# Eight-core Swin blocks and non-local attention: the constant products of TensorE are taken out

## The chip, the cores and the metric

One Trainium2 chip, all 8 cores, one launch. Every core works on its own 4 of the 32 images and never speaks to another. The metric is the device time of the slowest core in microseconds, the median of three runs.

## The reference

Two layers run one after the other. First, on tokens of 32 channels, a layer normalisation and two window-attention blocks (8x8 windows, 8 heads of 4 channels, a relative position bias, the second block shifted by 4 with a mask), each followed by an MLP. Then a non-local attention over all 1024 tokens of an image:

```python
t = layernorm(x.reshape(B, Cc, H * W).transpose(0, 2, 1), pe_g, pe_b)
for i, shift in enumerate((0, SHIFT)):
    qkv = layernorm(t) in windows @ qw + qb
    attn = softmax(q * SCALE @ k.T + bias (+ mask))
    t = t + (attn @ v) @ pw + pb
    t = t + gelu(layernorm(t) @ f1w + f1b) @ f2w + f2b
# second layer, xf: (image, 32 channels, 1024 tokens)
f = softmax(xf.T @ xf)                 # 1024 x 1024 per image
out = Wz @ (f @ (xf.T @ Wg.T + bg)).T + bz + x
```

## The kernel before, in words

The four images of a core lie on the 128 partitions, 32 channels each, and the 1024 tokens in two halves of 512 columns. Each engine has one program, written out in order by hand; semaphores join them, and nothing is reordered by a scheduler. So TensorE's products stand in the order of the code, and a product waits for its own semaphore and holds up all behind it.

The stages are these.

- **Start** (0 to 25 us). Constants, weights and the image halves are loaded. TensorE centres the tokens (`centred`, line 314), sums squares (`variances`, line 323), applies the centring again in another layout (`centred_aligned`, line 381) and folds the gains into the weights (`level_tensor`, line 1067; `fold_tensor`, lines 1008 and 1016).
- **First block** (25 to 93 us), 8 units of window pairs in `att_tensor`. For a unit TensorE makes scores for the maxima (line 576), VectorE reduces them, TensorE makes the scores for the exponential (lines 586, 592, 598), ScalarE takes the exponential, TensorE sums with it (612) and projects (628). The norms of the second half of the tokens run in pairs (lines 346 and 359).
- **Between the blocks** (93 to 120 us). The MLP of one half (`expand`, line 444; `contract`, line 460) and the first unit of the second block are woven together, by the callback `second_half`.
- **Second block** (to 178 us), then the last MLP half and the start of the non-local layer (178 to 194 us).
- **Non-local layer** (194 us to the end). `max_scores` and `exp_scores` make 128 products of 512 columns (line 1191). Twelve `max_scores` run ahead of the first `exp_scores`: from step `AHEAD` (4) to step `LEAD` (16) VectorE's maxima (line 1297) go with them alone. From step 16 on every step has one of each.

`keep_clock(bank, n)` makes n products of the 128x128 constant `centre` with itself into a bank of PSUM that nobody reads. No semaphore is raised by them and nobody waits for them. A product of 32-bit floats is two matmul instructions and two weight loads in the trace, so the 40 products called are 80 rows of line 386.

Of the kernel before, what the change touches and what calls it, by code (L numbers as in the profile page):

```python
# [13 lines left out]
P = 128  # L14
# [127 lines left out]
def build(nc, x, consts, spans, weights, places, biases, out):  # L142
    ctx = ExitStack()
    with ctx:
# [6 lines left out]
        ps = ctx.enter_context(nc.psum_tensor("ps", [P, 8, HALF], F32))  # L151
# [6 lines left out]
        def const(name):  # L158
            return cst[:, spans[name][0]:spans[name][1]]

        ident, centre = const("ident"), const("centre")
# [116 lines left out]
        def after(eng, signal, count):  # L278

            if count > 0:  # L280
                eng.wait_ge(signal, count)
# [98 lines left out]

            nc.tensor.matmul(aligned(h), centre, half_cols(xa, h), start=True, stop=True).then_inc(s_al[h], 1)  # L381

        def keep_clock(bank, n):

            for _ in range(n):
                nc.tensor.matmul(ps[:, bank, 0:P], centre, centre, start=True, stop=True)  # L386

        def squares(act, n, h):
            act.wait_ge(s_cen[h], n + 1)
            nc.scalar.activation(sq[:, h].rearrange("p (i t) -> p i t", i=QUAD), centres, ACT.Square).then_inc(s_sq[h], 1)  # L390
# [146 lines left out]
        def att_tensor(pe, u0, n, mlp, ahead, src):  # L537
            blk = u0 // n
# [171 lines left out]
            else:  # L710
                contract(pe, blk, 0)
            project(end - 1, 1, end)
            if blk == 0:
                keep_clock(3, 2)

        def att_scalar(act, u0, n, mlp, ahead):
            blk = u0 // n
# [448 lines left out]
        LEAD = 16  # L1166
# [11 lines left out]
        AHEAD = QUEUED  # L1178

        def block_and_half(m):  # L1180

            s = m % (2 * BLOCKS)
            return (s % QUEUED, s // QUEUED) if m < BLOCKS else (s // 2, s % 2)
# [17 lines left out]
        def nl_tensor(pe):  # L1201
            def max_scores(m):
                i, s = divmod(m, 2 * BLOCKS)
                if s == 0:
                    pe.wait_ge(n_ops[i], OPERANDS)

                if m in (AHEAD, BLOCKS):
                    for signal in n_first:
                        pe.wait_ge(signal, 1 + m // BLOCKS)
                after(pe, n_red, m - 2)  # L1210
                scores(ps[:, m % 3, :], lop[0:P - 1], rop[0:P - 1], i, *block_and_half(m)).then_inc(n_mx, 1)

            def max_scores_ahead(m):
                max_scores(m)

            def max_rows(u):
                pe.wait_ge(n_m8, u + 1)

                after(pe, n_cr, u)
                after(pe, n_gv, (u + 1) // 2)  # L1220
                after(pe, n_nd, u - 2)
                nc.tensor.transpose(pm, m8[:, u % 2, :], ident).then_inc(n_mt, 1)

            def values(i):

                pe.wait_ge(n_cr, 2 * i + 1)
                for m in range(BLOCKS):
                    mm = nc.tensor.matmul(pg[:, m, :], lop[:, i, m * P:(m + 1) * P], gw[:], start=True, stop=True)
                mm.then_inc(n_g, 1)

            def exp_scores(e):
                u, nb = divmod(e, BLOCKS)
                if nb == 0:
                    pe.wait_ge(n_c[u], 16)
                after(pe, n_exp, e - 2)
                scores(ps[:, 3 + e % 3, :], lop, rop, u // 2, nb, u % 2).then_inc(n_s, 1)

            def sums(u, q):
                pe.wait_ge(n_exp, BLOCKS * u + QUEUED * (q + 1))
                if q == 0:  # L1240
                    pe.wait_ge(n_gv, u // 2 + 1)
                    after(pe, n_y, u)
                for s in range(QUEUED):
                    nb = QUEUED * q + s
                    mm = nc.tensor.matmul(py[C * s:C * s + C, :], gv[:, u // 2 % 2, nb, :], e3[:, nb, :],  # L1245
                                          start=(q == 0), stop=(q == 1))
                mm.then_inc(n_pv, 1)

            def finish(u):

                pe.wait_ge(n_y, u + 1)

                if u % 2 == 0:
                    pe.wait_ge(n_gv, min(u // 2 + 2, IMGS))
                pe.wait_ge(n_cr, min(u + 3, PARTS))
                after(pe, n_nd, u)
                for o, w in ((pnum, v("wz")), (pden, const("den"))):
                    for q in range(QUAD):
                        mm = nc.tensor.matmul(o[C * q:C * q + C, :], w, ys[:, u % 2, q * P:(q + 1) * P],
                                              start=True, stop=True)  # L1260
                mm.then_inc(n_z, 1)

            def rest():
                for step in range(STEPS):
                    e = step - LEAD
                    if AHEAD <= step < SCORES:
                        max_scores(step)
                    if AHEAD <= step < LEAD:
                        keep_clock(3, 1)
                    if 0 <= e < SCORES:  # L1270
                        exp_scores(e)
                    if (q := one_of(e - SUMS_LAG - QUEUED + 1, QUEUED, 2 * PARTS)) is not None:
                        sums(q // 2, q % 2)
                    if (u := one_of(step - ROWS_AT, BLOCKS, PARTS)) is not None:
                        max_rows(u)
                    if (i := one_of(step - VALUES_AT, 2 * BLOCKS, IMGS)) is not None:
                        values(i)
                    if (u := one_of(e - FINISH_AT, BLOCKS, PARTS)) is not None:
                        finish(u)

            return max_scores_ahead, rest
# [251 lines left out]
        @block.tensor  # L1533
        def _(pe):
            pe.wait_ge(s_const, CONST_LOADED)
            keep_clock(1, 2)
            pe.wait_ge(s_x[0], 16)
            centred(pe, 0, 0, xa)
            keep_clock(1, 1)
            variances(pe, 0, 0)  # L1540
            centred_aligned(pe, 0)
            pe.wait_ge(s_x[1], 16)
            pe.wait_ge(s_ln[0], 1)
            centred(pe, 0, 1, xa)
            level_tensor(pe)
            pe.wait_ge(s_aff[0], 1)
            pe.wait_ge(s_sq[1], 1)
            centred(pe, 1, 0, xa)
            pe.wait_ge(s_rest, 16)
            fold_tensor(0)  # L1550
            variances(pe, 1, 0)
            fold_tensor(1)
            pe.wait_ge(s_ln[0], 2)
            variances(pe, 0, 1)
            pe.wait_ge(s_fold, 2)
            centred_aligned(pe, 1)
            pe.wait_ge(s_level, 2)
            pe.wait_ge(s_wset, 1)

            def first_scores(step):  # L1560
                if step == 0:
                    pe.wait_ge(s_aff[1], 1)
                    pe.wait_ge(s_ln[1], 1)
                    centred(pe, 1, 1, xa)
                    for blk in range(2):
                        fold_values(pe, blk)
                    keep_clock(2, 2)
                    pe.wait_ge(s_onehot, 1)
                elif step == 1:
                    variances(pe, 1, 1)  # L1570
                else:
                    pe.wait_ge(s_ind, 1)
                    pe.wait_ge(s_bst, 1)
                    pe.wait_ge(s_ln[1], 2)

            att_tensor(pe, 0, UNITS0, 2, first_scores, xa)

            pe.wait_ge(a_res, UNITS0)
            pe.wait_ge(s_ln[0], 4)
            centred(pe, 2, 1, xa)  # L1580
            pe.wait_ge(s_wset, 2)

            def second_half(step):
                if step == 0:
                    variances(pe, 2, 1)
                    keep_clock(1, 4)
                elif step == 1:
                    pe.wait_ge(s_ln[1], 3)
                    expand(pe, 0, 1)
                else:  # L1590
                    keep_clock(1, 3)
                    pe.wait_ge(a_mxx, UNITS0 + 1)
                    contract(pe, 0, 1)
                    pe.wait_ge(s_bst, 2)

            att_tensor(pe, UNITS0, UNITS0, 4, second_half, xb)
            pe.wait_ge(a_res, 2 * UNITS0)
            centred(pe, 4, 1, xb)
            keep_clock(0, 1)
            variances(pe, 4, 1)  # L1600
            keep_clock(0, 3)
            pe.wait_ge(s_ln[1], 5)
            expand(pe, 1, 1)
            pe.wait_ge(n_zero, 2 * IMGS)
            pe.wait_ge(s_gw, 1)
            max_scores_ahead, rest = nl_tensor(pe)
            for m in range(AHEAD - 1):
                max_scores_ahead(m)
            contract(pe, 1, 1)
            max_scores_ahead(AHEAD - 1)  # L1610
            keep_clock(3, 10)
            rest()

        @block.scalar
# [118 lines left out]
```

## Time and profile before

| what | us |
|---|---|
| median of three runs | 264.18 (264.0 to 264.87) |
| the profiled execution | 266.11 |
| its slowest core, first to last instruction | 264.3 |
| its other cores | 259.1 to 262.2 |

The profile is of that one execution, on core 0, its slowest. Times of rows are counted from the core's first instruction. In rows of a timeline the first number is the start, the second how long the merged group took; both are microseconds.

### The profile page before, as it was taken

What the parts mean: (1) busy time and instruction counts of PE and PEld (TensorE: products, weight loads), DVE (VectorE), ACT (ScalarE), POOL (GpSimd) and SP (SyncE); (2) the same over time, 40 slices, a digit from 0 to 9 for tenths busy, and PEclk for the clock granted to TensorE, in tenths of its full rate; (3) what the DMA queues carried; (4) which work ended last, traced back from release to release, by engine and by line L of the source; (5) the groups of instructions that cost most, each with busy time, mean ns of one, the idle gap of its engine ahead of it and who ended that gap; (6) DMA issues with size and microseconds to landing.
All of it is one profiled execution on the core that took longest, in us unless ns stands there. A gap on an engine that the chain in (4) does not pass through costs nothing.

```text
span 264.3 us, 8315 instructions; the slowest of 8 cores (259.1 to 264.3 us)
## 1 busy us (share of the span) xinstructions
PE 230.6 (87%) x3320; PEld 140.8 (53%) x3320; DVE 159.7 (60%) x317; ACT 174.8 (66%) x420; POOL 103.4 (39%) x141
## 2 busy tenths in 40 slices
PE   2978998999989876989999998986689999999881
PEld 1455565666645453456677655643277465655330
DVE  2137698877645348365767773424399878787312
ACT  1464677788778759646878776854323787777870
POOL 4323476766466151519888854210000001111120
PEclk9999999999999979979999999997599999999999
DMA  6428000000005100000003300001145500101001
GB/s 147 144 73 206 20 5 2 4 2 0 4 2 137 26 2 2 0 2 1 4 2 82 82 5 2 2 2 48 36 108 127 135 10 16 26 15 23 18 10 22
DMA packets 7622, 10.30 MB, mean 39 GB/s; under 512 B 1920, under 2 KB 4128, under 8 KB 7584
## 3 DMA queue, kind: packets, MB, share of 16 engines
q1 hardware_dynamic: 7136, 8.98, 14.2%
q10 hardware_dynamic: 448, 0.79, 1.0%
q8 instruction: 27, 0.44, 0.7%
q14 instruction: 11, 0.09, 0.1%
HBM read 2.80 MB, written 0.52 MB: 13 GB/s over the span
## 4 chain that ended last, share of the span: by engine, by line
PE 73%; DVE 11%; ACT 4%; issue 4%; DMA 3%; POOL 2%; SPq 1%; POOLq 0%; DVEq 0%; ACTq 0%
PE ps L1191 13%; PE ps L592 6%; PE ps L586 6%; PE ps L1245 6%; PE ps L576 6%; PE ps L612 5%; PE ps L598 5%; DVE mneg L863 3%; PE ps L618 3%; PE ps L460 2%; PE ps L628 2%; PE ps L550 2%; PE ps L594 2%; DMA cst<-shape_constants 2%; PE ps L381 2%
## 5 line engine op out<-in xcount | busy, mean ns | idle before, releaser
L950 POOL TENSOR_TENSOR kbx<-k,cst 64x1024 fp32r<-64x1024 f32 x30 | 57.1, 1904 | 38.4 <-ACT k L731 28.0
L863 DVE TENSOR_REDUCE mneg<-ps 128x8 f32<-128x512 f32 x64 | 42.5, 688 | 22.0 <-PE ps L576 21.2
L1297 DVE TENSOR_REDUCE m<-ps 128x1 f32<-128x512 f32 x64 | 39.9, 676 | 12.8 <-PE ps L1191 12.6
L1191 PE MATMUL ps<-rop,lop 127*128 127x512 f32 (+1 forms) x128 | 41.3, 437 | 3.8 <-DMA rop<-lo 2.2
L745 ACT ACTIVATE ex<-ps 128x512 f32<-128x512 f32 x64 | 34.6, 601 | 9.3 <-PE ps L598 8.0
L1372 ACT ACTIVATE ex<-ps 128x512 f32<-128x512 f32 x64 | 34.7, 604 | 5.6 <-PE ps L1191 5.5
L1386 POOL TENSOR_TENSOR tmp<-nd,rcp 128x128 f32<-128x128 f32 x7 | 3.2, 460 | 75.1 <-DVE rcp L1313 75.1
L1191 PEld LDWEIGHTS ps<-rop,lop 127*128 127x128 f32 (+1 forms) x128 | 22.3, 193 | 17.3 <-issue 5.7
L576 PE MATMUL ps<-kbx,qm 128*128 128x512 f32 x64 | 26.3, 458 | 5.4 <-DVE mneg L863 4.1
L592 PE MATMUL ps<-bst,keyhot 128*128 128x512 f32 x64 | 27.3, 427 | 0.0
L598 PE MATMUL ps<-mxx,ind 128*128 128x512 f32 x64 | 25.2, 393 | 0.0
L855 DVE SCALAR_TENSOR_TENSOR qx<-ps,folds,cst 128x512 f32<-128x512 f32 x32 | 22.4, 743 | 1.6 <-ACT k L731 1.5
L739 ACT ACTIVATE qm<-q 32x128 fp32r<-32x128 f32 x64 | 19.6, 306 | 0.8
L592 PEld LDWEIGHTS ps<-bst,keyhot 128*128 128x128 f32 x64 | 12.0, 188 | 15.1 <-issue 13.1
L386 PE MATMUL ps<-cst 128*128 128x128 f32 x80 | 15.4, 321 | 5.3 <-DMA cst<-shape_constants 5.3
L586 PE MATMUL ps<-qx,k 32*64 32x512 f32 x256 | 19.4, 666 | 0.0
L612 PE MATMUL ps<-ex,vx 128*32 128x64 f32 x1024 | 18.0, 223 | 1.6 <-ACT lden L769 0.6
L612 PEld LDWEIGHTS ps<-ex,vx 128*32 128x32 f32 x1024 | 15.6, 111 | 6.1 <-issue 4.8
L576 PEld LDWEIGHTS ps<-kbx,qm 128*128 128x128 f32 x64 | 11.9, 196 | 11.3 <-issue 8.9
L1245 PE MATMUL ps<-ex,gv 128*32 128x512 f32 x128 | 17.1, 604 | 0.8 <-ACT ex L1372 0.7
L959 POOL TENSOR_TENSOR ots<-nd,rden 128x256 f32<-128x256 f32 x14 | 10.3, 737 | 17.8 <-ACT rden L772 17.1
L386 PEld LDWEIGHTS ps<-cst 128*128 128x128 f32 x80 | 13.5, 222 | 7.1 <-DMA cst<-shape_constants 5.3
(133 smaller groups left out, 354.9 us busy)
## 6 DMA issues: line engine op xcount, KB each, us to landing
kbx<-byr SPq DMA_DIRECT2D x4, 256.0 KB, 3.6
kbx<-bmq SPq DMA_DIRECT2D x4, 256.0 KB, 4.3
kbx<-bmq SPq DMA_DIRECT2D x8, 128.0 KB, 3.3
lop<-hi SPq DMA_DIRECT2D x6, 128.0 KB, 2.3
rop<-hi SPq DMA_DIRECT2D x6, 128.0 KB, 2.4
xa<-x_dram ACTq DMA_DIRECT2D x2, 256.0 KB, 6.2
byk<-biases_dram SPq DMA_DIRECT2D x4, 128.0 KB, 6.7
xq<-xb SPq DMA_DIRECT2D x32, 16.0 KB, 1.8
```

The lines of the kernel that those rows point to most:

```text
L576: nc.tensor.matmul(ps[:, 2 + at % 2, :], qm[:, b, t].rearrange("p j n -> p (j n)"), kbx[:, b, t].rearrange("p h m -> p (h m)"), start=True ...
L586: nc.tensor.matmul(ps[WTOK * w:WTOK * w + WTOK, EXP_BANKS[i], :], k32[r, b, w], qx[r, b, w].rearrange("p h n -> p (h n)"), start=True, sto ...
L592: nc.tensor.matmul(o, keyhot[:], bst[:, blk], start=False, stop=False)
L598: nc.tensor.matmul(o, ind[:, i], mxx[:, b].rearrange("p h n -> p (h n)"), start=False, stop=True).then_inc(a_s, 1)
L612: mm = nc.tensor.matmul(po[32 * g:32 * g + 32, WTOK * i:WTOK * i + WTOK], vx[:, b, i, h, :], ex[:, b, i, WTOK * h:WTOK * h + WTOK], start= ...
L745: nc.scalar.activation(ex[:, b, i, :], ps[:, EXP_BANKS[i], :], ACT.Exp).then_inc(a_exp, 1)
L863: nc.vector.tensor_reduce(mneg[:, b, NH * t:NH * t + NH], ps[:, 2 + at % 2, :].rearrange("p (h m) -> p h m", h=NH), AX_X, ALU.max, negate= ...
L950: nc.gpsimd.tensor_tensor(pairs(kbx, b, a)[r], k32[r, b].unsqueeze(2).broadcast_to([64, 2, NH, WTOK]), head8[r].unsqueeze(1).unsqueeze(3). ...
L1191: return nc.tensor.matmul(out, lhs[:, i, nb * P:(nb + 1) * P], rhs[:, i, h * HALF:(h + 1) * HALF], start=True, stop=True)
L1245: mm = nc.tensor.matmul(py[C * s:C * s + C, :], gv[:, u // 2 % 2, nb, :], e3[:, nb, :], start=(q == 0), stop=(q == 1))
L1297: nc.vector.tensor_reduce(m16[:, i % 2, nb, half:half + 1], ps[:, m % 3, :], AX_X, ALU.max).then_inc(n_red, 1)
L1372: nc.scalar.activation(e3[:, e % BLOCKS, :], ps[:, 3 + e % 3, :], ACT.Exp).then_inc(n_exp, 1)
```

## The change

Every call of `keep_clock` goes, and the function with it: 2 products ahead of the first `centred`, 1 ahead of the first `variances`, 2 in `first_scores`, 2 at the end of the first block, 4 and 3 in `second_half`, 1 and 3 about the last `variances`, 10 ahead of `rest()`, and 1 in each of the 12 steps from 4 to 15 of the non-local layer. Nothing else is touched: no wait, no order, no buffer.

```diff
-        def keep_clock(bank, n):
-
-            for _ in range(n):
-                nc.tensor.matmul(ps[:, bank, 0:P], centre, centre, start=True, stop=True)
...
             project(end - 1, 1, end)
-            if blk == 0:
-                keep_clock(3, 2)
...
                     if AHEAD <= step < SCORES:
                         max_scores(step)
-                    if AHEAD <= step < LEAD:
-                        keep_clock(3, 1)
                     if 0 <= e < SCORES:
                         exp_scores(e)
...
             pe.wait_ge(s_const, CONST_LOADED)
-            keep_clock(1, 2)
             pe.wait_ge(s_x[0], 16)
             centred(pe, 0, 0, xa)
-            keep_clock(1, 1)
             variances(pe, 0, 0)
...
                     for blk in range(2):
                         fold_values(pe, blk)
-                    keep_clock(2, 2)
                     pe.wait_ge(s_onehot, 1)
...
                 if step == 0:
                     variances(pe, 2, 1)
-                    keep_clock(1, 4)
                 elif step == 1:
                     pe.wait_ge(s_ln[1], 3)
                     expand(pe, 0, 1)
                 else:
-                    keep_clock(1, 3)
                     pe.wait_ge(a_mxx, UNITS0 + 1)
                     contract(pe, 0, 1)
...
             centred(pe, 4, 1, xb)
-            keep_clock(0, 1)
             variances(pe, 4, 1)
-            keep_clock(0, 3)
             pe.wait_ge(s_ln[1], 5)
             expand(pe, 1, 1)
...
             max_scores_ahead(AHEAD - 1)
-            keep_clock(3, 10)
             rest()
```

## Rows read from the trace of the kernel before

**Rows 1.** The page: span; PE's busy tenths and granted clock in 40 slices.

```profile
span 264.3 us, 8315 instructions; the slowest of 8 cores (259.1 to 264.3 us)
...
PE   2978998999989876989999998986689999999881
...
PEclk9999999999999979979999999997599999999999
```

**Rows 2.** The source line 386: the constant products, minimum, median and maximum ns.

```profile
L386 PE MATMUL ps<-cst x80: 272/276/583, 5.3 to 202.5; 128*128 128x128 f32 x80
```

**Rows 3.** Timeline of PE, core 0, 0 to 30 us.

```profile
5.29 1.22 PE L386 MATMUL ps<-cst 128*128 128x128 f32 x4 [5.29 <-DMA cst<-shape_constants]
6.44 0.73 PE L314 MATMUL ps<-xa,cst 32*32 32x128 f32 x32
...
11.41 1.44 PE L1067 MATMUL ps<-gained,cst 128*128 128x160 f32 x4
...
23.18 1.23 PE L386 MATMUL ps<-cst 128*128 128x128 f32 x4
25.14 1.19 PE L576 MATMUL ps<-kbx,qm 128*128 128x512 f32 x2 [0.73 <-POOL kbx L950]
```

**Rows 4.** Tiles xa and wts, 0 to 20 us: ns, first and last start; landing.

```profile
L1618 ACTq DMA_DIRECT2D xa<-x_dram x2: 414/434/454, 0.7 to 1.2; - x2
...
DMA to landing us min/median/max: 4.8/6.2/7.5
...
L1058 POOL TENSOR_SCALAR gained<-wts x2: 317/318/318, 9.3 to 10.1; 128x64 f32<-128x64 f32 x2
```

**Rows 5.** Timeline of PE, core 0, 92 to 110 us.

```profile
92.96 0.71 PE L386 MATMUL ps<-cst 128*128 128x128 f32 x4
...
95.89 0.76 PE L550 MATMUL ps<-wv,hs 128*128 128x128 f32 x2 [1.75 <-POOL hs L939]
...
98.10 1.68 PE L386 MATMUL ps<-cst 128*128 128x128 f32 x8
...
101.82 1.09 PE L444 MATMUL ps<-hn,level 32*32 32x512 f32 x16 [0.81 <-DVE hn L413]
...
105.71 1.45 PE L460 MATMUL ps<-ge,wts 32*32 32x256 f32 x32 [1.02 <-DVE mxx L872]
107.09 1.11 PE L586 MATMUL ps<-qx,k 32*64 32x512 f32 x16
...
109.40 0.49 PE L592 MATMUL ps<-bst,keyhot 128*128 128x512 f32 x1
```

**Rows 6.** Timeline of PE, core 5, 84 to 116 us.

```profile
92.36 0.77 PE L550 MATMUL ps<-wv,hs 128*128 128x128 f32 x2 [1.82 <-issue]
...
98.29 1.96 PE L444 MATMUL ps<-hn,level 32*32 32x512 f32 x16 [0.32 <-DVE hn L413]
...
107.04 0.50 PE L592 MATMUL ps<-bst,keyhot 128*128 128x512 f32 x1
```

**Rows 7.** Stretches of core 0: length; PE, PEld, DVE, ACT, POOL busy; clock.

```profile
95.80:99.20 3.40, 3.31 (x43) 2.73 (x44) 1.00 (x2) 1.62 (x6) 1.24 (x3) 0.50 0.00 0
...
181.10:191.30 10.20, 6.73 (x57) 2.37 (x56) 2.65 (x5) 5.13 (x6) 0.00 (x0) 0.50 0.22 53
...
203.00:211.00 8.00, 8.00 (x40) 3.71 (x40) 7.46 (x14) 6.30 (x12) 0.00 (x0) 1.00 0.69 155
```

**Rows 8.** A stretch of core 1, same columns.

```profile
23.50:29.90 6.40, 6.34 (x58) 3.23 (x59) 5.62 (x12) 3.71 (x12) 2.08 (x3) 0.50 0.31 74
```

**Rows 9.** Timeline of PE, core 0, 186 to 205 us.

```profile
189.08 2.34 PE L460 MATMUL ps<-ge,wts 32*32 32x256 f32 x32
191.35 0.50 PE L1191 MATMUL ps<-rop,lop 127*128 127x512 f32 x1
191.69 2.40 PE L386 MATMUL ps<-cst 128*128 128x128 f32 x20
194.54 0.47 PE L1191 MATMUL ps<-rop,lop 127*128 127x512 f32 x1 [0.45 <-DVE rop L1198]
194.84 0.39 PE L386 MATMUL ps<-cst 128*128 128x128 f32 x2
194.98 0.48 PE L1191 MATMUL ps<-rop,lop 127*128 127x512 f32 x1
```

**Rows 10.** Timeline of DVE, core 0, 186 to 208 us.

```profile
198.41 5.10 DVE L1297 TENSOR_REDUCE m<-ps 128x1 f32<-128x512 f32 x8
```

## The prediction

> **What bounds the kernel now.** I read the page first. The slowest core's span is 264.3 us, TensorE is busy in eight to ten tenths of nearly every slice, and the granted clock is at its upper level except in three places, slices 15, 18 and the two slices 28 and 29 (a slice is 6.6 us) [rows 1]. So the question is what TensorE does at each place of a constant product, whether it would have waited there anyway, and what its clock does next.
>
> The source line of the constant products gives 80 matmul instructions (40 products) of 276 ns in the median [rows 2]. These overlap: four of them take 0.71 us in a stretch with the upper level and 1.22 us at the start [rows 3, 5], so 0.71/4 = 0.18 us and 1.22/4 = 0.31 us of TensorE's time each, at most. The latter tells that the start runs at 1.2 GHz, though the page has a 9 there: before its first record core 0 shows full clock, and the durations decide. Core 1, which has records, shows 0.50 from 23.5 to 29.9 us [rows 8].
>
> Then I read the timeline of PE at each place, and the stretches with their clock. Between the blocks the clock falls to 1.2 GHz from 95.8 to 99.2 us, with the present products in it [rows 7]; it is at 1.2 GHz from 181.1 to 191.3, also with the present products [rows 7].
>
> **The change part by part.**
>
> *The start, -0.9 us.* Constants arrive at 5.29 us, the two products take TensorE until the first `centred` at 6.44 [rows 3]. The first image half was issued at 0.7 and took 4.8 us, so it was there at 5.5 [rows 4]. The first `centred` can begin at 5.55: 6.44 - 5.55 = 0.89. The load of the weights could take this back: `gained` is ready at 10.1 + 0.32 = 10.42 [rows 4], and its product now starts at 11.41 [rows 3]; 0.89 earlier is 10.52, just behind. So the gain passes through. All of the start is then a chain of products, activations and folds. Bounds: 0.9 if all passes, 0 if a load takes it back.
>
> *The third product of the start and the two of `first_scores`, 0.* The two stand at 23.18 and TensorE waits another 0.73 us for GpSimd's `kbx` behind them [rows 3]. Cover: that spread. The clock is down there with them as without them and rises only about 30 us, after 6.4 us of nearly gapless work (6.34 of 6.40 busy) in which none of them stands [rows 8].
>
> *Between the blocks, +3.0 us.* As instructions they cost nothing: the eight at 98.10 end at 99.78, and the maxima's scores behind them wait for `kbx` and `qm`. But what raises the clock at 99.2? From 95.8 to 99.2 TensorE was busy 3.31 us [rows 7], and the eight constant instructions began at 98.10 [rows 5], 1.1 us of the stretch before the rise. Without them TensorE is empty from 98.1 to about 100.3, and the rise does not come at 99.2. The next stretch has holes too (it waits 0.81 us for `hn`, 1.02 us for `mxx` [rows 5]), and the six instructions that fill it go as well. I therefore expect the lower level through `expand`, `contract` and line 586. Prices:
> - until `contract`: core 5 shows it, for its clock is low until after `expand`, which takes 1.96 us there against 1.09 [rows 5, 6]. From line 550 to the first line 592 it needs 107.04 - 92.36 = 14.68 us, core 0 109.40 - 95.89 = 13.51. That is +1.17.
> - `contract`: 2.34 us at the lower level against 1.45 [rows 5, 9], +0.89.
> - line 586: 1.11 us at the upper level [rows 5]; by the ratio of `expand` (1.96/1.09) 2.0, +0.9.
> Together 2.96, call it 3.0. Least: only core 5's 1.2 us, if the clock rises at `contract`. Most: 4.5, if the pairs of line 346 and the scores of line 592 are slow too, or if the later dip in slice 18 [rows 1] grows.
>
> *About the last `variances`, 0.* The clock is already low from 181.1 with these four products [rows 7], and what follows waits for `hn` and for transfers. Bounds: 0 to +0.5 (on a core that kept its clock, `contract`'s 0.89 would be due; such cores aren't the slowest).
>
> *The ten products ahead of `rest()` and the twelve inside, +2.2 us.* The twenty instructions cover 191.69 to 194.09, and 0.45 us later VectorE's `rop` releases the next product [rows 9]. As instructions they are hidden, behind VectorE's splitting. The twelve in the steps are hidden behind the maxima: eight take 5.10 us, 0.64 each [rows 10], against 0.14 us for a constant product (from 194.84 to 194.98 [rows 9]). Removed, TensorE is empty from 191.7 to 194.54, 2.85 us, and then has one product of 512 columns for every 0.64 us: 512 columns at 2.4 GHz are 0.21 us of work, a third. I expect the clock at 1.2 GHz from about 195 on. While VectorE sets the pace, a product at 0.43 us still fits under 0.64, so until step 16 (about 202.5) it costs nearly nothing; 0 to 0.5 for the values' products. From step 16 on TensorE has no hole at all, 8.00 of 8.00 us busy with VectorE at 7.46 [rows 7]: every microsecond at half clock loses half a microsecond. How long it lasts I take from core 1 after 23.5: up to 6.4 us of gapless work at 0.50 before the rise [rows 8]. Between 2.5 and 6.4 us of low clock lose 1.2 to 3.2 us; I take 4.4 us, a loss of 2.2. Least: 0, if the clock stays up.
>
> Sum: -0.9 + 3.0 + 2.2 = +4.3 us, 266.11 + 4.3 = 270.4 for an execution under the profiler. That one was 1.9 us above the median, 264.18. Against the median: **268.5 us**, +1.6%.
>
> **A rule against the trace.** The trace's clock fell at 95.8 although TensorE's longest hole ahead of it was 1.75 us [rows 5], and that is no longer than holes elsewhere that cost nothing; so sparse work is enough for a fall, and the steps 4 to 15 would be sparse. The Trainium skill, "TensorE: Matmul & The Clock Gate", in its closing table of what matters for a kernel, ties a mid-kernel drop to an idle gap between bursts; on that reading neither place has a gap long enough, the clock would be kept, and the sum would be the start's alone, 263.3. Where they differ the row decides; it weighs the rival "clock kept" below.
>
> **The rivals.**
> - *Clock kept* (0.09). Nothing is lost but the instructions: 264.18 - 0.9 = 263.3 us, faster. The place is 99.2 us and 194.8 us: if the other products alone hold or raise the clock there. For it: the twelve ahead of the exponentials and the MLP's products are real work of 2 us. Against it: 95.8 to 99.2 was filled to 3.31 of 3.40 by the products that go. It decides if less than 0.9 us is lost to the clock in both places together.
> - *Only one place loses its clock* (0.22). Between the blocks alone: 264.18 - 0.9 + 3.0 = 266.3; the non-local layer alone: 264.18 - 0.9 + 2.2 = 265.5. For it: cores 5 and 6 differ from core 0 in when the clock falls. The Trainium skill, same page, Part 1, advises to count a ramp of the clock as under 1% of a span, which as an estimate is under 2.6 us; either loss here fits under that, both together do not.
> - *Gain and loss cancel* (0.07): a later dip (slice 18 [rows 1]) goes because the clock is low or the work denser beforehand, worth some 1.7 us, together with a short cold start of step 16 (1.2 us) and 1.2 between the blocks: -0.9 + 1.2 + 1.2 - 1.7 = -0.2.
> - *The forecast* (0.62): 266.8 to 271.5.
>
> **How the numbers follow.** What this measurement can tell from no change is about 0.3%, 0.8 us. Faster (under 263.4): 0.09, from clock kept. Same: 0.08. Slower: 0.83. The range of 8 in 10 leaves out the clock kept (263.3) and the worst tail above 271.5, where both lower-level stretches are at their longest: 264.8 to 271.5.
>
> **What the new profile would show.** The first `centred` at 5.5 us and the next stages 0.9 us earlier (start right). Core 0's granted clock at 0.50 from about 95 to beyond 105, `expand` near 1.96 and `contract` near 2.34 us in every core (second term). A stretch of 0.50 from about 195 to 206, products of line 1191 a good 0.43 us apart after step 16, and the steady pace of the steps unchanged later (third term). The forecast is wrong if `contract` of the first block still takes 1.45 us, if the clock is 1.00 after 195, or if a wait of DMA swallows the start's 0.9 us.

## The result, and the profile after

The changed kernel takes 267.14 us (266.45 to 268.97, four runs) against 264.18 us before; the ratio is 1.0111, 95% interval 1.007 to 1.0153, so 1.1% slower, +3.0 us. The forecast was 268.5 us. In some executions the cores of one die show a lower clock and a longer span; the ratios here leave these out. The profiled execution took 267.41 us, with a span of 265.6 us on core 3, its slowest; the other cores took 260.7 to 265.0. Seven of eight cores of before stand between 259.1 and 262.2, seven of eight of the changed kernel between 260.7 and 265.0. The source lost lines, so that its later line numbers are 5 to 9 lower: 545 is 550 of before, 439 is 444, 455 is 460, 571 is 576, 581 is 586, 587 is 592 and 1184 is 1191; 314 and 346 kept theirs.

The page of the changed kernel, answering to [rows 1]: span, PE in busy tenths, granted clock in 40 slices of 6.64 us.

```profile
span 265.6 us, 8156 instructions; the slowest of 8 cores (260.7 to 265.6 us)
...
PE   1877989999889646989999999983859999999881
...
PEclk9955899999999957579999999996565999999998
```

TensorE's busy tenths fell where the products went (most in slices 14 and 15, 28 and 30), and the clock's dips are wider: slices 15 to 18 and 28 to 31, where before there were two single slices and a pair. The low slices 3 to 5 belong to the start, which ran at the lower clock before as well: there core 0 of before has no record of its clock, and its durations told.

The stretches of core 3 of the changed kernel, by its clock's turns (start and end, length, busy us of PE, PEld, DVE, ACT, POOL, then the clock), answering to [rows 7]:

```profile
92.80:103.00 10.20, 6.21 (x58) 3.14 (x59) 5.13 (x9) 6.61 (x18) 3.54 (x7) 0.50 0.00 0
103.00:106.40 3.40, 1.68 (x37) 0.86 (x36) 2.19 (x4) 3.33 (x9) 0.80 (x1) 1.00 0.02 5
106.40:116.70 10.30, 9.95 (x106) 4.21 (x90) 2.93 (x7) 4.19 (x8) 3.01 (x2) 0.50 0.00 0
181.50:191.80 10.30, 6.64 (x84) 2.08 (x84) 3.67 (x8) 5.49 (x7) 0.00 (x0) 0.50 0.20 52
195.20:205.40 10.20, 9.56 (x25) 6.00 (x24) 8.87 (x17) 1.17 (x4) 0.00 (x0) 0.50 0.66 151
```

Two of the same kind for core 1, the second slowest, where the clock rises only once between the blocks and not at all between 181.9 and 205.8:

```profile
93.20:110.20 17.00, 11.89 (x126) 4.98 (x126) 9.35 (x18) 10.15 (x25) 7.25 (x9) 0.50 0.00 1
181.90:205.80 23.90, 18.74 (x82) 9.63 (x83) 16.32 (x33) 8.74 (x14) 0.00 (x0) 0.50 0.39 91
```

And for core 2, one of six typical cores: low for 10 us between the blocks, then up until 179.0 us.

```profile
93.70:103.90 10.20, 6.75 (x60) 3.58 (x61) 5.19 (x8) 6.60 (x17) 3.00 (x7) 0.50 0.00 0
103.90:120.00 16.10, 12.68 (x221) 6.92 (x220) 9.70 (x19) 10.29 (x27) 6.39 (x7) 1.00 0.01 2
```

TensorE's timeline of core 3 between the blocks, answering to [rows 5]:

```profile
94.34 0.76 PE L545 MATMUL ps<-wv,hs 128*128 128x128 f32 x2 [1.81 <-issue]
...
98.75 1.19 PE L571 MATMUL ps<-kbx,qm 128*128 128x512 f32 x2 [2.13 <-ACT qm L732]
100.26 1.96 PE L439 MATMUL ps<-hn,level 32*32 32x512 f32 x16 [0.32 <-DVE hn L408]
...
105.31 1.66 PE L455 MATMUL ps<-ge,wts 32*32 32x256 f32 x32 [1.60 <-DVE mxx L865]
106.90 2.01 PE L581 MATMUL ps<-qx,k 32*64 32x512 f32 x16
108.84 1.48 PE L346 MATMUL ps<-xb,cst 32*32 32x128 f32 x32
110.26 0.80 PE L587 MATMUL ps<-bst,keyhot 128*128 128x512 f32 x1
```

`contract` (line 455) tells the cores apart. In core 1 it runs at the lower clock, in core 0, as in five others, at the upper one:

```profile
105.63 2.33 PE L455 MATMUL ps<-ge,wts 32*32 32x256 f32 x32 [1.09 <-DVE mxx L865]
103.81 1.45 PE L455 MATMUL ps<-ge,wts 32*32 32x256 f32 x32 [1.46 <-DVE mxx L865]
```

In core 3 `expand` takes 1.96 us and line 581 2.01, as forecast; from line 545 to line 455 it is 10.97 us (9.82 in [rows 5]), and to the first bias scores 15.92 against 13.51.

The same engine and core at the entry of the non-local layer, answering to [rows 9]:

```profile
189.28 2.34 PE L455 MATMUL ps<-ge,wts 32*32 32x256 f32 x32
191.55 0.59 PE L1184 MATMUL ps<-rop,lop 127*128 127x512 f32 x1
194.74 0.81 PE L1184 MATMUL ps<-rop,lop 127*128 127x512 f32 x2 [2.60 <-DVE rop L1191]
196.16 3.19 PE L1184 MATMUL ps<-rop,lop 127*128 127x512 f32 x5 [0.61 <-DVE m L1288]
...
200.54 1.72 PE L1221 MATMUL ps<-gw,lop 128*128 128x32 f32 x8
202.10 4.06 PE L1184 MATMUL ps<-rop,lop 127*128 127x512 f32 x9
```

The hole ahead of 194.74 is there. VectorE's order is as before, one product for one maximum, until line 1221 (1.72 us where before it was 1.04) makes TensorE late just as both kinds of scores begin.

The next table has differences between the starts of certain matmuls, taken from the traces of all cores. The columns are: start of the first `centred`; the span from unit 2 to unit 6 of the first block (first `bst` product of each), which holds the first pairs of line 346; from line 550 to `contract`; from `contract` to the first `bst` product; from there to the next unit's; and from the 13th to the 21st product of line 1191. Each entry is the median of eight cores, with the extremes where they differ by more than 0.1 us. The first column has medians alone; single cores start anywhere from 4.3 to 7.4 us.

```
kernel        first    units 2-6           550-460             460-592           next unit          1191: 12-20
before        6.13  29.62 (29.47-29.65)   9.82 (9.72-10.98)  3.70              10.58 (9.03-10.59)  3.82
after         5.74  30.40 (30.12-30.68)  10.98               3.70 (3.69-5.33)   9.03 (9.02-11.24)  5.65
```

From the slowest core before (core 0) to the slowest after (core 3) the 1.3 us between their spans are: first `centred` -0.75, the folding of the start -1.55 and the first unit -0.28 (core 3 has its clock up for 3.4 us from 10.9 us on, core 0 has no such record), units 2 to 6 +1.03, from line 550 to the next unit +3.06 (24.10 to 27.16), from the last `expand` to the first product of line 1191 -1.53, products 12 to 28 of that line +1.15, all else +0.2.

### The profile page after: what moved, and what is told of

Its sections match the earlier page's. It is cut to its first block, busy times and chain, and to the rows that moved or that the text cites. A ratio compares the mean times of both kernels' runs of the same rounds, so it can differ in the third digit from the quotient of the medians.

```text
span 265.6 us, 8156 instructions; the slowest of 8 cores (260.7 to 265.6 us)
## 1 busy us (share of the span) xinstructions
PE 223.7 (84%) x3240; PEld 131.4 (49%) x3240; DVE 159.7 (60%) x317; ACT 174.6 (66%) x420; POOL 103.4 (39%) x141
## 4 chain that ended last, share of the span: by engine, by line
PE 74%; DVE 11%; issue 5%; ACT 4%; DMA 3%; POOL 1%; SPq 1%; POOLq 0%; ACTq 0%; DVEq 0%
PE ps L1184 14%; PE ps L587 7%; PE ps L581 6%; PE ps L1238 6%; PE ps L571 6%; PE ps L593 5%; PE ps L607 5%; DVE mneg L856 3%; PE ps L613 3%; PE ps L623 2%; PE ps L455 2%; PE ps L545 2%; DMA xa<-x_dram 2%; PE ps L589 2%; PE ps L381 2%
## 5 line engine op out<-in xcount | busy, mean ns | idle before, releaser
L1184 PE MATMUL ps<-rop,lop 127*128 127x512 f32 (+1 forms) x128 | 42.7, 461 | 4.8 <-DVE rop L1191 2.6
L571 PE MATMUL ps<-kbx,qm 128*128 128x512 f32 x64 | 27.6, 480 | 7.9 <-DVE mneg L856 3.9
L1184 PEld LDWEIGHTS ps<-rop,lop 127*128 127x128 f32 (+1 forms) x128 | 24.2, 207 | 20.1 <-issue 5.4
L587 PE MATMUL ps<-bst,keyhot 128*128 128x512 f32 x64 | 28.3, 442 | 0.0
L593 PE MATMUL ps<-mxx,ind 128*128 128x512 f32 x64 | 26.0, 406 | 0.0
L571 PEld LDWEIGHTS ps<-kbx,qm 128*128 128x128 f32 x64 | 12.6, 207 | 15.0 <-issue 9.7
L593 PEld LDWEIGHTS ps<-mxx,ind 128*128 128x128 f32 x64 | 12.6, 197 | 2.3
```

Of the source, the lines that this page charges most:

```text
L571: nc.tensor.matmul(ps[:, 2 + at % 2, :], qm[:, b, t].rearrange("p j n -> p (j n)"), kbx[:, b, t].rearrange("p h m -> p (h m)"), start=True ...
L587: nc.tensor.matmul(o, keyhot[:], bst[:, blk], start=False, stop=False)
L593: nc.tensor.matmul(o, ind[:, i], mxx[:, b].rearrange("p h n -> p (h n)"), start=False, stop=True).then_inc(a_s, 1)
L1184: return nc.tensor.matmul(out, lhs[:, i, nb * P:(nb + 1) * P], rhs[:, i, h * HALF:(h + 1) * HALF], start=True, stop=True)
```

## The experiments

All are timed against runs of the kernel before on the same chip. The table has the columns of the one above, from one profiled execution of each kernel.

```
kernel        first    units 2-6           550-460             460-592           next unit          1191: 12-20
no_start      5.50  30.27 (30.11-30.69)  10.00 (9.82-10.98)  3.70               9.04               3.82
no_between    6.17  29.47 (29.46-29.64)  10.98 (10.59-10.99) 3.70 (3.69-4.84)   9.04               3.82
no_tail       6.07  29.55 (29.46-29.64)  10.40 (9.71-10.99)  3.69               9.04 (9.02-10.57)  5.65 (5.49-5.65)
pad_five      5.45  29.49 (29.47-29.66)  10.22 (10.20-10.86) 4.86 (3.69-5.62)   9.04 (9.03-11.23)  5.65
no_ten        6.27  29.61 (29.48-29.65)   9.82 (9.36-10.99)  3.70               9.04 (9.03-10.58)  3.81
no_twelve     6.33  29.56 (29.47-29.68)  10.05 (9.48-10.99)  3.69               9.04 (9.02-10.60)  5.65 (5.20-5.65)
moved         5.30  29.49 (29.45-29.93)   9.50 (9.12-10.28)  3.70               9.04               3.83
moved_six     5.87  29.49 (29.47-29.66)   9.11               3.70               9.03               3.83
six_only      6.28  29.63 (29.46-29.64)   9.11               3.70               9.03               3.83
after_six     5.33  30.40 (29.84-30.42)   9.98 (9.64-10.28)  5.62 (3.69-5.62)  11.23 (9.03-11.24)  5.65
six_tail      5.52  29.50 (29.45-29.65)   9.11               3.69               9.02               3.83
fitted        5.49  29.47 (29.45-29.62)   9.11 (9.11-9.38)   3.70               9.04               3.83 (3.82-4.10)
```

### The start alone: no_start

```diff
-            keep_clock(1, 2)
             pe.wait_ge(s_x[0], 16)
             centred(pe, 0, 0, xa)
-            keep_clock(1, 1)
...
-                    keep_clock(2, 2)
```

> The kernel before without the three places of constant products ahead of the first unit (2, 1 and 2 products). Theory of the forecast: every core starts its first centring about 0.9 us sooner after the constants land and keeps that to the end, about 263.4 us, with the clock and all later stages as before. Rival, code loading: with 20 fewer TensorE instructions the places at which its code is fetched move, so that the unit of the first block that holds the pairs of line 346 takes 8.9 to 9.5 us instead of 8.45 from its first line of bias scores to the next unit's, as in the changed kernel, and about half to all of the 0.9 us is given back: 263.8 to 264.3 us.

Measured: ratio 0.9982, interval 0.9953 to 1.0011, 264.61 against 264.82 us: no difference that can be told. The first `centred` is now TensorE's first product and waits for the image, as its timeline of core 3 has it:

```profile
4.61 0.74 PE L314 MATMUL ps<-xa,cst 32*32 32x128 f32 x32 [4.61 <-DMA xa<-x_dram]
```

Over the 40 cores of five kernels of the tables that have the start's products (before, no_between, no_tail, no_ten, no_twelve) its median start is 6.3 us, over the 40 of after, no_start, pad_five, moved and moved_six 5.7: 0.6 us, not 0.9. As single cores scatter by some 0.7 us, this 0.6 is known to about 0.3 us. And as much, 0.65 us in the median (30.27 less 29.62), is given back in units 2 to 6. All eight cores show it, in the same place. In the timeline of core 5:

```profile
74.93 0.42 PE L346 MATMUL ps<-xa,cst 32*32 32x128 f32 x9 [0.81 <-issue]
```

TensorE stands still for 0.26 to 0.82 us between the 23rd and the 24th of the 32 matmul instructions of line 346, where nothing of the program makes it wait. The changed kernel has the hole at the same instruction, here on core 3:

```profile
70.72 0.99 PE L346 MATMUL ps<-xa,cst 32*32 32x128 f32 x23
72.52 0.42 PE L346 MATMUL ps<-xa,cst 32*32 32x128 f32 x9 [0.81 <-issue]
```

The total of no_start is not the price of the start's products alone. In its profiled execution the second dip between the blocks is gone in all eight cores (9.04 us in the column "next unit"), and the wait ahead of the first product of line 1191 is at its least, 2.9 us, in all of them; the last section comes back to this wait.

### The same code length ahead of it: pad_five

The changed kernel, with one call more:

```diff
                     for blk in range(2):
                         fold_values(pe, blk)
+                    keep_clock(2, 5)
```

> The changed kernel with five constant products put in once, in the callback of the first unit where TensorE waits anyway, so that TensorE's code behind them lies where it lay before, up to the end of the first block. Code loading theory: the unit with the pairs of line 346 takes 8.3 to 8.5 us again instead of 8.9 to 9.5, every core is 0.5 to 1.0 us faster than in the changed kernel, about 266.4 us. Rival (that unit is slow for another reason, such as the clock or the cores' start): it stays at 8.9 to 9.5 us and the time at 267.1. The five products may cost up to 1 us themselves in the callback, at the lower clock; the first unit's rows tell.

The timeline of its core 3 has line 346 in one piece again, and units 2 to 6 take 29.5 us in all cores:

```profile
69.61 1.03 PE L346 MATMUL ps<-xa,cst 32*32 32x128 f32 x32
```

So the hole depends on how many of TensorE's instructions stand ahead, and not on which of the two places they stand in. That it is the loading of code is borne out by the packets of the instruction queue (26 with 0.43 MB on the page of the changed kernel). In all 16 cores of after and no_start one such packet begins 1.8 to 2.2 us ahead of the hole and takes 0.9 to 1.5 us, and TensorE goes on 1.3 to 1.5 us after its end. In pad_five and before the packet ends 1.8 to 2.4 us ahead of the same instruction, and there is no hole.

The time did not follow, though: ratio to before 1.0085 (1.0051 to 1.0118), 267.2 us, not to be told from the changed kernel's. With five products at about 22 us the clock rises some 3 us sooner, the stage from line 576 to the first `bst` product takes 4.10 us in place of 5.62, but the next units take 14.63 in place of 13.93. Up to the second block all this is a gain: line 550 starts there at 94.8 us in the median of the 16 cores of after and no_start, at 94.6 us where the start's products stand as before (48 cores of six kernels), and at 93.3 us in the 40 cores of the five kernels with five products in the callback. It is lost between the blocks, with 4.86 us instead of 3.70 from `contract` in the median core and 11.23 in the next unit in core 5, the slowest. My expectation of 266.4 us missed that.

### Between the blocks alone: no_between

```diff
-            if blk == 0:
-                keep_clock(3, 2)
...
-                    keep_clock(1, 4)
...
-                    keep_clock(1, 3)
```

> The kernel before without the 2, 4 and 3 products between the blocks. Theory (clock): granted clock 0.50 for about 10 us from 93 on in every core and longer in one or two; from line 550 to contract 11.0 us instead of 9.8; the later dip at 115 is gone in most cores, which gives them 1.5 us back, so most cores are no slower, and the time of the slowest rises by the unlucky ones: +1 to +3 us. Rival (the forecast's own): all cores lose about 3 us. Rival (nothing but instructions): no change.

Measured: ratio 1.0108 (1.0041 to 1.0176), from three runs of 264.81, 267.13 and 267.88 us, against 264.82 us in the median. The clock in core 1:

```profile
95.80:109.50 13.70, 10.03 (x109) 3.93 (x107) 7.91 (x16) 9.26 (x22) 5.05 (x3) 0.50 0.00 1
```

and six of the eight cores have it at 0.50 for 10.2 us, cores 1 and 5 for 13.7. Against core 0 of before the six lose 1.16 us to `contract` and gain 1.54 us in the next unit, where five of the eight cores of before had a second dip; only the two that also lose 1.1 us behind `contract` are slower.

One execution is a small sample of this: in the four kernels that have these nine products and the start as before (before, no_tail, no_ten, no_twelve) 9 of 32 cores have the second dip and 12 of 32 the 11.0 us to `contract`. Together the three stages take 22.1 to 24.1 us there, 23.7 in the median; in the 16 cores of no_between and after they take 23.7 to 27.2, again 23.7 in the median. The spans of the timed runs agree: the median core of no_between has 261.0 us, as before (261.1), and its slowest 264.7 against 263.0, in the mean of the runs. So the loss of these nine products is in how the clock falls in the worst core of an execution, and not in every core, as the first theory of this run says.

### The non-local layer alone: no_tail, no_ten, no_twelve

no_tail takes out both, the other two one each:

```diff
-            keep_clock(3, 10)
             rest()
...
-                    if AHEAD <= step < LEAD:
-                        keep_clock(3, 1)
```

> The kernel before without the ten products ahead of rest() and the twelve inside the steps. Theory (clock): 0.50 from about 195 to 203, the eight products 12 to 20 of the non-local layer take 5.6 us instead of 3.8 and the next eight 0.4 less, so every core loses 1.3 to 1.5 us: +1.4 us. Forecast: +2.2 us. Rival (only instructions): no change.

Measured: ratio 1.0064 (1.0033 to 1.0096), 266.54 us, +1.7 us. Products 12 to 20 take 5.65 us in all but one core (5.49), 1.83 more; the next eight take 0.2 us less in the median. Of the 1.83 us, 1.05 are lost on products 12 to 16, ahead of step 16 (3.80 us against 2.75). Core 0, by the turns of its clock:

```profile
180.00:203.90 23.90, 19.12 (x85) 9.82 (x85) 15.82 (x33) 8.88 (x13) 0.00 (x0) 0.50 0.40 91
203.90:211.00 7.10, 7.10 (x39) 4.00 (x38) 6.02 (x11) 5.13 (x12) 0.00 (x0) 1.00 0.50 113
```

> The kernel before without the ten products ahead of rest(), the twelve in the steps kept. Theory (sparse work loses the clock): TensorE is empty for 2.5 us about 192, but the twelve fill the steps to about half, so the clock falls briefly or not at all: 3.8 to 4.5 us for products 12 to 20 of the non-local layer, time +0 to +0.7 us. Rival (the ten do it all): 0.50 until about 203 as without both, 5.6 us and +1.5 us.

Measured: 1.0024 (0.9998 to 1.005), 265.5 us; 0.6 us of an effect that is just not clear of none. Core 1:

```profile
180.80:197.90 17.10, 12.65 (x75) 7.18 (x76) 10.13 (x22) 7.05 (x9) 0.00 (x0) 0.50 0.34 82
197.90:205.00 7.10, 7.10 (x42) 5.29 (x41) 6.58 (x13) 3.05 (x7) 0.00 (x0) 1.00 0.49 111
```

Without the ten the clock comes up late, at 192 to 198 us, but the twelve bring it up before step 16; products 12 to 20 take 3.81 us, and only the eight ahead of them are 0.2 to 1.1 us slower, which the expectation had put one stage too late.

> The kernel before without the twelve products in the steps, the ten kept. Theory (sparse steps lose the clock): it is up at 191 and falls in the steps, about 197 to 200, and is back only when step 16 has begun: 4.5 to 5.6 us for products 12 to 20, time +0.7 to +1.7 us. Rival (the steps hold the clock by themselves once it is up): 3.8 us and no change.

Measured: 1.0057 (1.0025 to 1.0088), 265.9 us, not to be told from no_tail. Core 0:

```profile
190.30:197.10 6.80, 5.54 (x29) 3.42 (x27) 6.59 (x16) 1.89 (x3) 0.00 (x0) 1.00 0.55 125
197.10:203.90 6.80, 6.59 (x19) 4.95 (x19) 5.54 (x11) 1.32 (x4) 0.00 (x0) 0.50 0.52 116
```

The ten keep it up until 197 us here (194.6 to 198.5 in the eight cores), then it falls in the sparse steps, and is down as step 16 begins, at 201.8. Of the 22 products the twelve matter and the ten hardly do: products 12 to 20 take 5.65 us in the median core without the twelve and 3.81 without the ten.

### The start's products moved, and six more: moved, moved_six, six_only

```diff
-            keep_clock(1, 2)
...
-            keep_clock(1, 1)
...
-                    keep_clock(2, 2)
+                    keep_clock(2, 5)
...
             centred(pe, 2, 1, xa)
+            keep_clock(1, 6)
```

moved has only the first three edits, six_only only the last line, moved_six all.

> The kernel before with the three constant products of the start taken out and put beside the two of the first unit's callback, where TensorE waits for the spread: five there, so TensorE's code lies as before behind it. Theory: 0.9 us at the start are gained and kept, since the unit with line 346 stays at 8.45 us; the clock rises about 3 us sooner, as with the five put into the changed kernel, worth another 0.7 us. 263.2 us against 264.8 before, or 0.5 us more where the clock between the blocks falls at an unlucky time. Rival: the start's products never cost anything, because the first image half lands that late: no change.

Measured: 0.993 (0.9889 to 0.9972), 263.25 us against 264.84. Line 346 has no hole of the kind above, and the clock between the blocks is low for 3.4 to 6.8 us only.

> The same with six more constant products behind the centring between the blocks, where TensorE is empty for 1.8 us until the first values. Theory (sparse work loses the clock there): the fall at 94 to 96 does not come, from line 550 to contract takes 9.0 to 9.7 us, another 0.5 to 1.2 us faster than without the six: 262.5 us. Rival: the clock falls all the same because of the sparse 5 us before: no change; or the six delay the values: slower by up to 0.5 us.

Measured: 0.9876 (0.9839 to 0.9913), 261.79 us. Core 0 has no dip at all there:

```profile
92.00:110.00 18.00, 13.91 (x256) 8.26 (x244) 11.13 (x21) 12.68 (x30) 8.79 (x13) 1.00 0.01 2
```

> The kernel before with six constant products more, behind the centring between the blocks, and nothing taken out. Theory: the clock no longer falls between the blocks; 9.1 us from line 550 to contract instead of 9.8 (or 11.0), no later dip (9.04 us in place of 10.6 in the unit behind). The slowest core is one that had both, so 264.8 - 0.7 - 1.5 = 262.6 us at best, 263.5 if the slowest core is slow for its start. Rival: the gain of the kernel with the six was its moved products': no change.

Measured: 0.9901 (0.9863 to 0.9938), 262.66 us, 2.4 us faster than before with nothing taken away. All eight cores take 9.11, 3.70 and 9.03 us in the three stages: 21.84 us, where core 0 of before took 24.10. This is the counterpart of the change, and the cleanest evidence for the clock: products that nobody reads, put where TensorE stands still. They too move the code behind them, and how much of the 2.4 us that made is not shown; the 9.11 us with the clock up in all cores are the clock's.

### Those six alone in the changed kernel: after_six

```diff
             centred(pe, 2, 1, xa)
+            keep_clock(1, 6)
```

> The changed kernel with only these six products. Theory: six products where TensorE has been sparse longest keep the clock at 94 us, and with it all that the changed kernel lost between the blocks in its slowest cores: 9.1 to 10.5 us to contract, 3.7 and 9.04 us behind it in all cores. The non-local layer still takes 5.6 us for products 12 to 20. Time 265.2 us against 267.1 for the changed kernel. Rival: without the four and three products behind them the clock falls a few us later all the same, inside the first unit: 266.5 us or more.

Measured: 1.0129 (1.0079 to 1.0178), 268.93 us. My theory fell here. Core 5, the slowest:

```profile
92.00:99.40 7.40, 4.06 (x130) 2.91 (x98) 3.67 (x8) 4.89 (x13) 4.61 (x11) 1.00 0.01 2
99.40:119.80 20.40, 17.58 (x149) 7.82 (x149) 9.38 (x18) 11.37 (x23) 4.42 (x4) 0.50 0.00 1
```

The timeline of its TensorE has the cause, the hole of 2.37 us where four products stood before:

```profile
94.39 1.60 PE L386 MATMUL ps<-cst 128*128 128x128 f32 x12
...
97.12 0.50 PE L323 MATMUL ps<-sq,cst 32*32 32x128 f32 x32
99.99 1.19 PE L576 MATMUL ps<-kbx,qm 128*128 128x512 f32 x2 [2.37 <-POOL kbx L948]
```

The six hold the clock over the first hole, and it falls at the second, 4 to 7 us later, and is then low through `expand`, `contract`, the pairs and the bias scores of five of eight cores: 5.62 and 11.2 us. The three stages together take 26.5 us in the median core, against 23.7 in the changed kernel; the times of the two, 1.0129 and 1.0111, can't be told apart. A fall put off costs more stage time than one at once, if what stands behind it is denser. The six need the nine behind them; the rival of this run was right.

### The tail filled too: six_tail, six_tail_fitted

To moved_six were added, first (six_tail):

```diff
-            keep_clock(0, 3)
+            keep_clock(0, 10)
             pe.wait_ge(s_ln[1], 5)
             expand(pe, 1, 1)
+            keep_clock(0, 8)
```

then (six_tail_fitted) five instead of the ten, and three ahead of the last centring:

```diff
+            keep_clock(0, 3)
             pe.wait_ge(a_res, 2 * UNITS0)
             centred(pe, 4, 1, xb)
...
-            keep_clock(0, 3)
+            keep_clock(0, 5)
```

> The kernel with the start's products moved and the six added, and seven more behind the last variances and eight behind the last expand, where TensorE waits. Theory: the clock is kept from 176 to 191 too, expand takes 1.09 us instead of 1.96 and contract 1.45 instead of 2.34; what bounds there is VectorE and ScalarE, so of 1.8 us perhaps 1 us reaches the end: 260.8 us against 261.8. Rival: the waits there are for transfers and table loads and nothing is gained, or code loading moves onto the path: 261.8 or more.

Measured: 0.9849 (0.9806 to 0.9893), 261.02 us. In core 2, TensorE from 175 to 191 us, where before the clock was low for 10 us:

```profile
175.00:191.00 16.00, 14.12 (x157) 10.61 (x157) 9.96 (x22) 7.43 (x10) 0.00 (x0) 1.00 0.25 59
```

The first four products of line 1191 take 5.44 us instead of 7.01 in all cores. In five cores the clock fell at 175 to 177 us nonetheless, and then the ten products, at half the clock, held up `expand` by 1.5 us (5.59 us from the last instruction of the last centring, in place of 4.07).

> The kernel before it with the tail's products fitted to the holes: three ahead of the last centring, five instead of ten ahead of the last expand, eight behind it. Theory: the clock does not fall at 175 in any core, the 1.5 us by which ten products at the lower clock held up expand are gone (4.07 us from the last centring to expand in all cores), and contract is at 1.45 us: 260.0 us against 261.0. Rival: the clock falls all the same, at another moment: 261.0 us or more.

Measured: 0.9835 (0.9799 to 0.9872), 260.75 us against 264.68: 1.65% below the kernel before and, by the two ratios, some 2.7% below the changed one. From 28 us on the clock stays up in all eight cores until 4 to 6 us before their end, and the 4.07 us are there. Against six_tail its gain of 0.14 points lies inside both intervals.

## Why the prediction came out as it did

The direction, the two places of the losses and the time within the range were right. The sum was too high by 1.3 us (+4.3 against +3.0). Of its three terms only the one between the blocks has the time that was given, and that is luck, as its mechanism was another. Measured alone the three give -0.5, +2.9 and +1.7 us, together +4.1; the intervals are too wide to say whether they add up to the +3.0 of the whole change or not.

**The start, forecast -0.9.** The products did cost time, about 0.6 us. The step that failed is that the edit has no price downstream, "so the gain passes through": 20 instructions fewer moved a stall of 0.3 to 0.8 us into line 346. no_start measures the whole term: -0.5 us by its ratio, interval -1.2 to +0.3. The forecast had no word on code; its bound of 0 named a load of weights, which is not what took the gain.

**Between the blocks, forecast +3.0 in every core.** The part to `contract` was right: +1.16 in the median core of the changed kernel, where 1.17 was worked out from core 5. What failed is the step that reads "I therefore expect the lower level through `expand`, `contract` and line 586": in six of eight cores the clock was back before `contract`, which took 1.45 us there, by the forecast's own words a sign of its being wrong. Against core 0 of before these cores stand at 1.16 - 1.55 = -0.4 us, as the later dip (slice 18) went, which the prediction had named only in a rival. The forecast's way is found in cores 1 and 3 alone, +1.63 and +1.24 behind `contract`, and in core 3 another +2.2 in the next unit against a core without a dip. As the metric is the slowest core, they set it: no_between loses 2.9 us (1.1 to 4.7), close to the 3.0 for the wrong reason. The forecast gave one course of the clock to all eight cores. A rival also said that the stretch from 95.8 to 99.2 us was filled by the products that go; only its last 1.1 us was.

**About the last `variances`, forecast 0.** The clock was low there anyway, as said. From the last centring to `expand` it is 4.31 us in all cores of before and 4.31 to 4.54 in the changed kernel. No run takes these four out by themselves.

**The ten and the twelve, forecast +2.2.** Measured alone +1.7 us. The low clock after 195 us came as forecast, but the term was added up from the wrong parts. It put the loss behind step 16: 4.4 us of low clock at half a microsecond each (its least value there, 2.5 us, has no row). In the changed kernel the clock is back 1.7 to 3.5 us after step 16 begins, and products 16 to 28 take 4.02 us against 3.66, so only 0.4 us is lost there. Up to step 16 the forecast expected nearly nothing, 0 to 0.5 us for the values' products; products 12 to 16 take 3.80 us against 2.75, so 1.05 us is lost there, with the values' products (1.72 us against 1.04) and the scores behind them. Within the term I had given the ten and the twelve one mechanism; no_ten and no_twelve show that the twelve carry it.

**The rule and the rivals.** "Clock kept" did not happen: in no_twelve the clock falls at 197.1 us after 6.8 us in which TensorE was busy 5.54, and its longest hole there is 0.72 us. The Trainium skill's "TensorE: Matmul & The Clock Gate", in its closing table, ties such a drop to a gap between bursts; this run has the drop without one, and here the run decides. In after_six, too, it falls, in a hole of 2.37 us; the prediction had taken 2.85 us for too short a gap by that table. The same page of the Trainium skill advises, in Part 1, to count a ramp as under 1% of a span: that agrees with no_tail (0.64%) and lies inside the interval for no_between (0.41 to 1.76%). The +3.0 us forecast between the blocks lies above the 2.6 us that a rival worked out from this as an estimate, though the rival says that it fits. "Only one place loses its clock" did not happen: both did, in all eight cores of the changed kernel. Of "gain and loss cancel" only the later dip's going came, in six of eight cores; the non-local layer's loss was in all eight, and the metric asks for the slowest.

What stays open: which core will have the long low stretch. Cores with equal code and nearly equal stages part there within one execution; the profiles show that the outcome depends on where the clock's turns fall in the program, and not what sets them.

## What to carry to other kernels

Products that nobody reads, put into TensorE's holes, can be worth more than a percent. They paid here where dense work follows within a few microseconds (the steps ahead of the exponentials, the gap between the blocks), and not where a load, not the clock, ends the hole (the start). Judge the holes of a sparse stretch together: the nine products of before were worth about 1.1%, six more in the first hole another 1.0%, and those six without the nine nothing, as they only moved the fall to where it costs more. A product put in or taken out also moves the code behind it, and with it stalls elsewhere. With a metric that takes the slowest of eight cores, read the stage times of all eight: a median core that is no slower and a time that is slower are no contradiction.

## What the runs showed of the hardware

- A fixed number of TensorE instructions ahead puts a stall at a fixed instruction: 0.26 to 0.82 us inside line 346 in 16 of 16 cores of after and no_start and in 6 of 8 of after_six, in none of before and pad_five. TensorE goes on 1.3 to 1.5 us after the end of a packet of the instruction queue in those 16 cores.
- The same in the opposite direction: the first product of line 1191 starts 2.9 us after `expand` or up to 4.2. It is over 2.95 in 18 of 40 cores of the five kernels with the code length of before ahead of it (before, no_tail, no_ten, no_twelve, moved), in none of the 40 of after, no_start, no_between, pad_five and after_six, where less code stands ahead. In all 18 cores a packet of the instruction queue ends 1.3 to 1.5 us before that product; in the other 62 none begins in the 4 us ahead of it. The profile puts the wait down to a DMA, in core 0 of before and core 3 of the changed kernel:

```profile
187.53 1.62 PE L1191 MATMUL ps<-rop,lop 127*128 127x512 f32 x3 [2.20 <-DMA rop<-lo]
187.74 1.62 PE L1184 MATMUL ps<-rop,lop 127*128 127x512 f32 x3 [0.67 <-DMA rop<-lo]
```

  The change thus won up to 1.3 us there, in six of the eight cores of before, which no one had asked of it. In the four kernels with more products than before 13 of 32 cores wait longer than 2.95 us too, and 12 of these without such a packet; why is open.
- The clock at half costs dense work nearly half of its speed and waiting work little. `expand` takes 1.96 us at the lower level against 1.09. Between the blocks 6.8 us more of it cost 1.16 us up to `contract`; under the maxima's pace products 4 to 12 of line 1191 take 5.20 us at either level; products 12 to 16 take 3.80 us at the lower against 2.75.
